# A chain of transformer layers on one core: weights loaded one stage early, feed-forwards in one phase

**Profiler page.** How to read it: one execution, slowest core, us unless ns; L and a number is a source line. 1 busy time by engine, 2 the same in 40 slices (tenths; PEclk the granted TensorE clock), 3 DMA queues, 4 the chain that set the end, 5 groups by cost and what they waited for, 6 DMA issues and landing times. The chain is left out here.

```text
span 2756.9 us, 69032 instructions
## 1 busy us (share of the span) xinstructions
PE 2217.2 (80%) x22571; PEld 1694.6 (61%) x22578; DVE 1811.2 (66%) x5050; ACT 1337.6 (49%) x2817; POOL 1226.1 (44%) x1948
## 2 busy tenths in 40 slices
PE   4858987999968589499999946998467999997845
PEld 3648974666646478377777734666354888875523
DVE  5965545666668645488888644876554666657867
ACT  2434542333334256255555433444433888873346
POOL 4536526555334464577777422331241333333323
PEclk9968998999989589699999968999675999998968
DMA  7022210000000223100000000000000121210000
GB/s 280 14 99 76 72 48 21 13 12 13 6 5 1 74 88 86 42 12 10 10 10 9 2 8 15 2 0 2 8 1 29 55 66 54 65 43 4 1 21 23
DMA packets 81284, 96.29 MB, mean 35 GB/s; under 512 B 16594, under 2 KB 60508, under 8 KB 79004
## 3 DMA queue, kind: packets, MB, share of 16 engines
q1 hardware_dynamic: 72868, 76.73, 8.7%
q0 software_dynamic: 8192, 16.79, 2.1%
HBM read 56.12 MB, written 37.36 MB: 34 GB/s over the span
## 5 line engine op out<-in xcount | busy, mean ns | idle before, releaser
L1921 DVE TENSOR_TENSOR l2f_experts_h_lo<-l2f_experts_h,l2f_experts_h_hi 128x512 fp32r<-128x512 f32 x256 | 182.5, 734 | 143.9 <-ACT l2f_experts_h_hi L1845 143.8
L958 POOL TENSOR_TENSOR a_pm<-a_pt,tri_post 128x256 f32<-128x256 f32 x256 | 179.8, 732 | 94.2 <-ACT a_pt L616 94.2
L757 DVE TENSOR_REDUCE l1s_negm<-l1s_s 128x3 bf16<-128x384 f32 x256 | 131.3, 557 | 107.8 <-PE l1s_s L448 106.8
L1860 ACT ACTIVATE l2f_experts_h<-l2f_experts_f,l2f_experts_bias 128x512 f32<-128x512 f32 x256 | 174.8, 688 | 56.1 <-DVE l2f_experts_h_lo L1921 52.1
L1957 POOL TENSOR_TENSOR l2f_acc<-l2f_experts_tmp,l2f_acc 128x512 f32<-128x512 f32 x64 | 83.1, 1299 | 233.2 <-DVE l2f_experts_tmp L1891 233.2
L757 DVE TENSOR_REDUCE a_negm<-a_s 128x2 bf16<-128x512 f32 x256 | 164.6, 685 | 31.6 <-PE a_s L448 30.2
L616 ACT ACTIVATE l1s_pt<-l1s_st 128x768 f32<-128x768 f32 x128 | 96.9, 812 | 159.5 <-PE l1s_st L483 159.5
L1845 ACT ACTIVATE l2f_experts_h_hi<-l2f_experts_h 128x512 fp32r<-128x512 f32 x256 | 154.3, 632 | 0.0
L616 ACT ACTIVATE a_pt<-a_st 128x1024 f32<-128x1024 f32 x128 | 126.3, 1062 | 2.8 <-PE a_st L483 2.8
L632 ACT ACTIVATE a_q_hi<-a_pa 128x256 fp32r<-128x256 f32 x64 | 24.7, 385 | 191.0 <-PE a_pa L414 191.0
L1780 PE MATMUL l2f_experts_f<-l2f_x_hi,l2f_experts_w_hi 128*128 128x512 f32 x256 | 100.8, 394 | 10.8 <-POOL l2f_experts_w_lo L1947 10.8
(11 more groups left out here) (558 smaller groups left out, 7057.9 us busy)
## 6 DMA issues: line engine op xcount, KB each, us to landing
expert_rows<-zeros SPq DMA_DIRECT2D x16, 1056.0 KB, 16.8
l2f_experts_wrow<-weights_by_expert SPq DMA_DIRECT2D x64, 256.0 KB
l0f_w<-in_l0f_w SPq DMA_DIRECT2D x8, 640.0 KB
l0f_x_in_sb<-expert_rows SPq DMA_DIRECT2D x72, 64.0 KB
expert_rows<-l0f_y SPq DMA_DIRECT2D x72, 64.0 KB, 1.6
l1f_x_in_sb<-expert_rows SPq DMA_DIRECT2D x72, 64.0 KB
expert_rows<-l1f_y SPq DMA_DIRECT2D x72, 64.0 KB
l2f_experts_raw<-in_l2f_w SPq DMA_DIRECT2D x8, 512.0 KB
```

Source lines behind the costliest of these rows:

```text
L757: dve.tensor_reduce(dst, src, AX.X, ALU.max, negate=True).then_inc(max_done, 1)
L958: last = pool.tensor_tensor(pm[:, par, heads_, kt, :], pt[:, par, heads_, kt * (T + P):kt * (T + P) + P], K["tri_post"][:].unsqueeze(1).br ...
L1860: act.activation(h[:, j], psum_f[j][:], ACT.Gelu, bias=col(e, j)).then_inc(h_ready, 1)
L1921: dve.tensor_tensor(h_lo[:, pos % 2, j], h[:, j], h_hi[:, pos % 2, j].bitcast(F32), ALU.subtract)\
```

**Starting point.**

- median of 3 runs: 2756.06 us (2754.82 to 2758.47)
- the profiled execution's own time: 2758.62 us
- its span in the trace: 2756.9 us
- TensorE (PE) busy: 2217.2 us, 80% of the span
- VectorE (DVE) busy: 1811.2 us, 66%
- ScalarE (ACT) busy: 1337.6 us, 49%
- GpSimd (POOL) busy: 1226.1 us, 44%
- mean granted TensorE clock: 0.897 of full speed

**Reference program.**

```python
x = x + _L0_xattn_ref(_layernorm(x), ctx, ctx, ...)      # stage l0: cross attention, 16 heads of 8
x = x + _L0_ffn_ref(_layernorm(x), ...)                  # stage l0f: 8 experts, 2 per token
x = x + _L1_xattn_ref(_layernorm(x), ctx, ...)           # stages l1s (self, causal) and l1c (cross)
x = x + _L1_ffn_ref(_layernorm(x), ...)                  # stage l1f: 8 experts, 2 per token
x = x + _L2_xattn_ref(_layernorm(x), ctx, ...)           # stages a1, a1_mlp, a2, a2_mlp, see below
x = x + _L2_ffn_ref(_layernorm(x), ...)                  # stage l2f: 8 experts, all computed
x = x + _L3_xattn_ref(_layernorm(x), ctx, ...)           # stage l3: cross attention, 16 heads of 8
x = x + _L3_ffn_ref(_layernorm(x), ...)                  # stage l3f: two ternary linear layers

def _mha(x, y, ...):                                     # inside _L2_xattn_ref, called twice
    ...                                                  # attention, 16 heads of 32, with layer norms
    x_out = x + o @ li1_w + li1_b
    h = gelu(_ln(x_out, ln3_g, ln3_b) @ li2_w + li2_b)   # feed-forward 128 -> 512 -> 128
    return x_out + h @ li3_w + li3_b
```

**Modification.**

- Two buffers of 128 x 2560 float32 stay allocated for the whole program. A stage issues the loads of the next listed stage's weights into the buffer that it doesn't use itself, and waits at its own start on a counter of its own loads. This covers l0, l1s, l1c, a1, a1_mlp, a2, a2_mlp, the gate of l2f, the first two experts of l2f, l3 and l3f. The weights that multiply the 64-row context come padded to 128 rows, with the value bias as a row, so their clearing and the extra bias load go.
- In attention stages VectorE doesn't wait for the weights any more, and in l0, l1s, l1c and l3 it takes the first sequence's statistics before it clears tiles; in l3f the first statistics go ahead of the quantizing of the weights.
- In l0, l1c and l3 the matmuls into the sums wait for the transpose that reads the sums, no longer for the whole division; at the end of the stage the residuals come after the division.
- The two dense feed-forwards become one phase, `feed_forward`, pipelined over eight chunks of 512 tokens.

```diff
+class Ahead:
+    WIDTH = 2560
+    def __init__(self, nc, stack):
+        self.buffers = [stack.enter_context(nc.sbuf_tensor(f"ahead{i}", [P, self.WIDTH], F32)) for i in range(2)]
+        self.plans = 0
+        self.count = 0
+    def plan(self, **sources):
+        buffer = self.buffers[self.plans % 2]
+        self.plans += 1
+        tiles, loads, at = {}, [], 0
+        for name, src in sources.items():
+            width = int(math.prod(src.shape[1:]))
+            tile = buffer[0:src.shape[0], at:at + width]
+            if len(src.shape) == 3:
+                tile = tile.rearrange("p (c d) -> p c d", c=src.shape[1])
+            tiles[name] = tile
+            loads.append((tile, src))
+            at += width
+        assert at <= self.WIDTH
+        self.count += 16 * len(loads)
+        return Planned(tiles, loads, self.count)
+@dataclass
+class Planned:
+    tiles: dict
+    loads: list
+    count: int
+def fetch(sp, K, planned, after):
+    if planned is not None:
+        sp.wait_ge(K["ahead"], planned.count)
+    if after is not None:
+        for dst, src in after.loads:
+            sp.dma_start(dst, src).then_inc(K["ahead"], 16)
...
 def attention_rows(...)
         def _(sp):
-            for dst, src in loads:
-                sp.dma_start(dst, src).then_inc(loaded, 16)
-            if v_row:
-                sp.wait_ge(zeroed, 1)
-                sp.dma_start(wv[CK:CK + 1, :], bcast_row(biases[2], 1)).then_inc(loaded, 16)
-            sp.wait_ge(loaded, 16 * n_loads)
+            fetch(sp, K, W, after)
...
         def _(pe):
-            pe.wait_ge(loaded, 16 * n_loads)
-            if U == 1:
-                pe.wait_ge(zeroed, 1)
+            pe.wait_ge(K["ahead"], W.count)
...
+                elif paired:
+                    wait(pe, den_turned, n)
                 else:
                     wait(pe, norm_done, n)
...
         def _(dve):
-            dve.wait_ge(loaded, 16 * n_loads)
...
-                if inside(nw) and uw == U - 1 and store_t is None:
+                residual_now = inside(nw) and uw == U - 1 and store_t is None
+                if residual_now and inside(nn):
                     residuals(bw)
...
+                if residual_now and not inside(nn):
+                    residuals(bw)
+            run(dve, emit, lay if paired else None)
...
+def feed_forward(nc, name, K, src, base, out, more, *, W, after):
...
+        raw, bias, lb, ga = W.tiles["raw"], W.tiles["bias"], W.tiles["lb"], (W.tiles["gain"], W.tiles["shift"])
+        WB = raw.shape[1]
+        w_hi, w_lo = sb("w_hi", [P, WB], F32R), sb("w_lo", [P, WB], F32R)
+        st6, mv = sb("st6", [P, CT, 6]), sb("mv", [P, 2, CT, 2])
+        veps, rstd = sb("veps", [P, 2, CT]), sb("rstd", [P, 2, CT])
+        xn, x_t = sb("xn", [P, 2, CT, P]), sb("x_t", [P, 2, CH])
+        x_hi, x_lo = sb("x_hi", [P, 2, CH], F32R), sb("x_lo", [P, 2, CH], F32R)
+        h = sb("h", [P, HB, CH])
+        h_hi, h_lo = sb("h_hi", [P, 2, HB, CH], F32R), sb("h_lo", [P, 2, HB, CH], F32R)
+        acc = sb("acc", [P, 2, CH])
+        psum_t = ctx.enter_context(nc.psum_tensor(f"{name}_pt", [P, CH], F32))
+        psum_f = [ctx.enter_context(nc.psum_tensor(f"{name}_pf{i}", [P, CH], F32)) for i in range(HB)]
+        psum_y = [ctx.enter_context(nc.psum_tensor(f"{name}_py{i}", [P, CH], F32)) for i in range(2)]
+        psum_b = ctx.enter_context(nc.psum_tensor(f"{name}_pb", [P, CT, P], F32))
...
+        @block.vector
+        def _(dve):
+            def statistics(c):
+                wait(dve, stats, c)
+                wait(dve, xn_ready, c - 1)
+                for t in range(CT):
+                    last = dve.bn_stats(st6[:, t, :], src[:, c * CT + t, :])
+                last.then_inc(vstep, 1)
+                dve.wait_ge(vstep, c + 1)
+                for t in range(CT):
+                    last = dve.bn_aggr(mv[:, c % 2, t, :], st6[:, t, :])
+                last.then_inc(stats, 1)
+            def norm(c):
+                dve.wait_ge(rstd_ready, c + 1)
+                wait(dve, turned, c - 1)
+                for t in range(CT):
+                    last = dve.tensor_scalar(xn[:, c % 2, t, :], src[:, c * CT + t, :], mv[:, c % 2, t, 0:1],
+                                             rstd[:, c % 2, t:t + 1], ALU.subtract, ALU.mult)
+                last.then_inc(xn_ready, 1)
+            def low_parts(c):
+                for j in range(HB):
+                    dve.wait_ge(h_high, HB * c + j + 1)
+                    dve.tensor_tensor(h_lo[:, c % 2, j], h[:, j], h_hi[:, c % 2, j].bitcast(F32), ALU.subtract)\
+                       .then_inc(h_split, 1)
+            def outputs(c):
+                dve.wait_ge(y_done, c + 1)
+                wait(dve, back_done, c - 1)
+                dve.tensor_scalar(acc[:, c % 2], psum_y[c % 2][:], lb[:], None, ALU.add).then_inc(y_read, 1)
+            def add(c):
+                dve.wait_ge(back_done, c + 1)
+                dve.wait_ge(summed, len(others) * (c + 1))
+                dve.tensor_tensor(out[:, tiles(c), :], psum_b[:], more[0][:, tiles(c), :], ALU.add).then_inc(added, 1)
+            for s in range(-4, NCH + 2):
+                if s == -1:
+                    dve.wait_ge(K["ahead"], W.count)
+                if inside(s + 3):
+                    norm(s + 3)
+                if inside(s + 4):
+                    statistics(s + 4)
+                if inside(s + 1):
+                    low_parts(s + 1)
+                if inside(s):
+                    outputs(s)
+                if inside(s - 1):
+                    add(s - 1)
+            dve.wait_ge(added, NCH)
...
+            def split(i):
+                half = slice(i * WB // 2, (i + 1) * WB // 2)
+                pool.wait_ge(w_high, i + 1)
+                pool.tensor_tensor(w_lo[:, half], raw[:, half], w_hi[:, half].bitcast(F32), ALU.subtract)\
+                    .then_inc(w_split, 1)
...
+            def low_part(c):
+                pool.wait_ge(hi_ready, c + 1)
+                wait(pool, first_done, HB * (c - 1))
+                pool.tensor_tensor(x_lo[:, c % 2], x_t[:, c % 2], x_hi[:, c % 2].bitcast(F32), ALU.subtract)\
+                    .then_inc(lo_ready, 1)
+            def presum(c):
+                pool.wait_ge(xn_ready, c + 1)
+                for k, other in enumerate(others):
+                    if k:
+                        pool.wait_ge(summed, len(others) * c + k)
+                    pool.tensor_tensor(more[0][:, tiles(c), :], more[0][:, tiles(c), :], other[:, tiles(c), :], ALU.add)\
+                        .then_inc(summed, 1)
+            for s in range(-4, NCH + 2):
+                if inside(s + 4):
+                    rstds(s + 4)
+                if s in (-3, -2):
+                    split(s + 3)
+                if inside(s + 2):
+                    low_part(s + 2)
+                if inside(s):
+                    presum(s)
+        @block.scalar
+        def _(act):
+            def turn_copies(c):
+                act.wait_ge(turned, c + 1)
+                wait(act, lo_ready, c - 1)
+                wait(act, first_done, HB * (c - 1))
+                act.activation(x_t[:, c % 2], psum_t[:], ACT.Identity, scale=ga[0][:], bias=ga[1][:]).then_inc(x_t_ready, 1)
+                act.wait_ge(x_t_ready, c + 1)
+                act.activation(x_hi[:, c % 2], x_t[:, c % 2], ACT.Identity).then_inc(hi_ready, 1)
+            def high_part(c, j):
+                act.wait_ge(h_ready, HB * c + j + 1)
+                wait(act, y_done, c - 1)
+                act.activation(h_hi[:, c % 2, j], h[:, j], ACT.Identity).then_inc(h_high, 1)
+            def gelus(c):
+                for j in range(HB):
+                    act.wait_ge(first_done, HB * c + j + 1)
+                    wait(act, h_split, HB * (c - 1) + j + 1)
+                    act.activation(h[:, j], psum_f[j][:], ACT.Gelu, bias=bias[:, j:j + 1]).then_inc(h_ready, 1)
+                    if j:
+                        high_part(c, j - 1)
+                high_part(c, HB - 1)
+            act.wait_ge(K["ahead"], W.count)
+            for i in range(2):
+                half = slice(i * WB // 2, (i + 1) * WB // 2)
+                act.activation(w_hi[:, half], raw[:, half], ACT.Identity).then_inc(w_high, 1)
+            for s in range(-2, NCH):
+                if inside(s + 2):
+                    turn_copies(s + 2)
+                if inside(s + 1):
+                    gelus(s + 1)
...
+            def first(c):
+                pe.wait_ge(lo_ready, c + 1)
+                for i in range(HB):
+                    wait(pe, h_ready, HB * (c - 1) + i + 1)
+                    triple(psum_f[i][:], i, x_hi[:, c % 2], x_lo[:, c % 2], True, True).then_inc(first_done, 1)
+            def final(c):
+                wait(pe, y_read, c - 1)
+                for j in range(HB):
+                    pe.wait_ge(h_split, HB * c + j + 1)
```

(155 more changed lines are left out.)

185 lines of the change are left out of this document (77 added, 108 removed).

**Forecast.** Where the change acts, TensorE was taken to mostly wait, for another feed-forward phase or a stage's weights. Savings of 65 + 42 + 8 = 115 us off 2756 gave 2641 us, range 2600 to 2680 with 8 chances in 10.

**Effect.** Change in run time: -4.8%.

The kernel after takes 2624.76 us (median of 4 runs, 2621.8 to 2625.88), beside 2757.26 us for the kernel before on the same chip: 132.5 us less, ratio 0.952 (95% interval 0.9505 to 0.9535).

What follows compares the result with a forecast made beforehand.

Steps and rivals of the forecast that it cites:

- Feed-forwards: Two dense feed-forwards: in one phase, other work hides under matmuls, TensorE staying longest; 70 us less, taken as 65 for handshakes.
- Head, chunks and tail: Each one-phase feed-forward: about 10 us to first low part, 59 us of chunks, about 4 us after; some 74 us.
- Starts: Weight waits at starts: a2 nearly all of 7.6 us, five attention stages 5 to 6, last stage and experts about 4; 42 us.
- Divisions: l0, l3, l1c included: TensorE's 18.8 us wait in l0 and l3 ends earlier, VectorE nearly as loaded; only 8 us counted.
- The way to slower: Feed-forward chunks don't overlap, some 21 us each, two phases of 170 us; about 2826 us in all; slower given 0.03.

**Why the prediction was right in total, and where it was wrong.**

Forecast were 2641 us (2600 to 2680); measured were 2624.76 us. The main cause of the 132.5 us is the one-phase feed-forward: put alone into the kernel before, it took the kernel from 2757.95 to 2698.74 us, 59.2 us less. The rest is the stages' starts, 51.9 us by the traces, and the divisions with the residuals, 23.4 us by the run that undid both. Besides, the experts went 5.1 us faster and a2, behind its first score matmul, 4.1 us slower (see the last section). The total lies inside the range although one of its three terms was mis-sized threefold, since that term was small.

- **Feed-forwards, forecast 65 us, traces 61.7 us.** The argument held: statistics, splits, transposes and additions went under the matmuls, and TensorE stayed the longest engine (50.7 us busy of 56.5, VectorE 49.1). Head, chunks and tail were put at 10, 59 and 4 us; in the first feed-forward they took 13.8, 61.1 and 3.5 us. The head is longer because of GpSimd's order: the tokens' first high part lay ready 5.9 us before GpSimd took the low part, behind both halves of the weights (1.26 us each) and the third chunk's square root, for whose statistics it had waited 2.1 us. That the weights were there early counted for nothing in these two stages: with every load back in its own stage they took 77.6 and 78.5 us, beside 78.4 and 78.7.
- **Starts, forecast 42 us, traces 51.9 us.** That the wait for the weights would go nearly whole was right. Of the six attention stages a2 was put at 7.6 us and the others at 5 to 6 each; their first statistics came 3.6 to 7.5 us earlier in the stage. The forecast took the others to load at most as many tiles as a2, which loads nine; a1 loads eleven, and gained 7.2 us to its first statistics. The experts' 4.4 us were as forecast; the last stage was put at 4 us and gained 8.2, of which 7.7 came back when its loads were put back. With every load back in its own stage the kernel took 2662.59 us, 37.8 more than the kernel after. When GpSimd, besides, waited for the weights only where it reads them, it took 2643.31 us: so 18.6 us hang on the load being early. Of the 19.3 us between these two runs (some 13 by their ratios to the kernel before, as they come from two chips) the traces show 11.0 us in the attention stages, where GpSimd's wait had stood ahead of square roots and gathers; the rest lies in stages whose code did not differ. At the starts of l0, l1c and l3, 9.1 of the 17.2 us stayed even with the loads put back. They go with VectorE's not waiting for the weights, its taking the first statistics ahead of the clearing, and the clearing that was dropped; no run takes these apart.
- **Divisions, forecast 8 us, measured 23.4 us: the step that failed.** In l0 and l3 TensorE had waited 18.8 us for the division ahead of its matmuls into the sums. The forecast counted a part of that, since VectorE is nearly as loaded there, and took it for a matter of the steady state. That part was right: the steady states of l0, l1c and l3 lost 6.7 us. What was left out is the end of each stage, when no next sequence fills the gaps: there the last matmuls, the division, the projection and the residual followed one another, 4.6 to 6 us a sequence, and now it is 2.3 to 2.5 us. The three ends lost 17.0 us. With TensorE's wait for the division restored alone the kernel took 10.5 us more, with the residual ahead of the division alone 4.1 us more (not clear of noise by itself, but 6.1 us in the ends by the trace), with both 23.4 us more. The residual's move was not priced at all.
- **The way to slower did not come about.** The chunks overlap: 7.6 us each, not 21.

In its DMA: Bandwidth & Descriptors, section Rules for kernel authors, the Trainium skill advises to issue a transfer early and to wait on its semaphore late, so that its fixed cost overlaps with compute. The runs agree with both halves of the advice and show them apart: GpSimd's waiting late was worth 11.0 us in the attention stages, issuing early 18.6 us of the kernel's time on top.

**What to carry to other kernels.**

A pipelined stage has a start and an end that its steady state says nothing of: price them from the last sequences' rows, one by one, and multiply by the number of stages. When weights hold up a stage's start, first look which engine on the way to the first matmul waits for them without reading them; moving that wait can give a part of what an early load gives, without a buffer (here 11 of the 25 us by which the six attention stages had grown when their loads were put back). Two waits on one loop of dependence hide each other: undo both before calling one of them small (10.5 and 4.1 us alone, 23.4 together).

**What the runs showed of the hardware.**

One and the same stage reaches the full clock at different times. Behind its first score matmul a2 took 215.3 us in the kernel before and 219.4 in the kernel after, though it got there 7.5 us sooner. The early start need not cost that: the run with the residual ahead of the division has the same a2, loaded as early, and took 215.3 us there; the one with both halves of the division change undone took 215.0, the one with TensorE's wait alone restored 219.3. The start of a2 by stretch, from 14 us after its first transfer (us, PE, PEld, DVE, ACT, POOL, then granted clock, share of the DMA engines, GB/s), kernel after:

```profile
1640.00:1654.00 14.00, 12.16 (x133) 7.50 (x130) 6.47 (x16) 5.09 (x10) 2.36 (x4) 0.50 0.01 1
1654.00:1660.00 6.00, 5.18 (x91) 3.39 (x90) 3.67 (x14) 2.49 (x6) 1.87 (x4) 0.91 0.02 4
```

and with the residual ahead of the division:

```profile
1646.70:1660.70 14.00, 11.76 (x182) 7.90 (x182) 8.34 (x24) 7.61 (x15) 3.84 (x8) 0.88 0.01 3
1660.70:1666.70 6.00, 5.28 (x94) 3.76 (x95) 5.04 (x14) 2.85 (x7) 2.31 (x4) 1.00 0.01 3
```

In the first TensorE worked 12.16 of 14 us at half clock (0.50, 1.2 GHz) and got the full 2.4 GHz 29.1 us after the stage's start; in the second, with the same instructions ahead, the full clock stood from 20.0 us on. So some 4 us of this stage's time go with the instant at which the clock rose, which differs between kernels whose a2 is the same; with one trace of each, why it differs stays open. The Trainium skill, TensorE: Matmul & The Clock Gate, section What's actually happening, states that the clock has only these two levels; the stretches agree, as those in between (0.88, 0.91) hold a change.

One gain is not explained: the experts of l2f, TensorE busy without a gap in both, went 5.1 us faster after their first matmul; the products with the hidden activations took 389 ns each and not 394 to 395, at the full clock in both. It goes with the experts' new form, their weights in the shared buffers, and not with the early load: they took 389 ns in every run that has this form, also with the loads back in the stage, and 394 where the one-phase feed-forward alone was put into the kernel before.
